# Cross attention of a Perceiver block: values stationary and probabilities streaming, context taken relative to its last row, probabilities normalised before they are mixed, tail reordered

## The diff under test

The context is transposed and reduced by its last row (`nclT` is minus that row, transposed), so keys and values are those of the difference; the last key and the last value (`kl`, `vl`) are added back, the key as the bias of the copy that writes `kT`, the value as a column when the mixed result is taken. As the probabilities are normalised first and so sum to one, the last row needs no product of its own: `last_row`, `lastpv`, `vb` and its way through DRAM go. Mixing has the values (128 x 64) as stationary operand and the transposed probabilities (128 columns) as moving one; it writes the two halves of the partitions in turn. The result is already transposed, so the attention output is not transposed again (`out_t` goes); a mask (`headsel`) and a sum over the four heads of a group pick each head's own block. GpSimd (POOL) splits it into its two parts once per four batches. The first four output projections move into the last step. Elsewhere the last row's value product is one of 32 columns beside that of its key, and the memsets of `clT_hi` and `clT_lo` go.

```diff
-OUT_BANK = (0, 1, 2, 3, 4, 0, 1, 2)
+OUT_BANK = (6, 7, 0, 1, 2, 3, 2, 3)
...
-            sp.wait_ge(s["vl_ready"], 1)
-            sp.dma_start(vl_dram.rearrange("h b g d -> b g h d"),
-                         vl[:].rearrange("b (g h d) -> b g h d", g=NG, h=HG)).then_inc(s["vl_out"], 16)
-            sp.wait_ge(s["vl_out"], 16)
-            for h in range(HG):
-                src = vl_dram[h:h + 1].rearrange("o b g d -> o (b g d)").to_broadcast([S, B * NG * DX])
-                sp.dma_start(vb[h * S:(h + 1) * S].rearrange("p b g d -> p (b g d)"), src).then_inc(s["vb_in"], 16)
...
+            def attn_split(t):
+
+                cols = bass.ds(t * P, P)
+                pool.wait_ge(s["attn_ready"], (t + 1) * BT)
+                nc.gpsimd.tensor_tensor(xT_hi[:, :, cols], attnT[:, :, cols], ones[:].rearrange("p (k c) -> p k c", k=KD), ALU.mult)\
+                  .then_inc(s["at_hi_ready"], 1)
+                pool.wait_ge(s["at_hi_ready"], t + 1)
+                nc.gpsimd.tensor_tensor(xT_lo[:, :, cols], attnT[:, :, cols], f32(xT_hi[:, :, cols]), ALU.subtract).then_inc(s["at_lo_ready"], 1)
...
+                if r == 1 and not (isinstance(j, int) and j == 0):
+                    attn_split(j - 1)
...
-                nc.scalar.activation(cT_hi[:].rearrange("p k c -> p (k c)"), ps[:, WORK], ACT.Copy).then_inc(s["cT_hi_ready"], 1)
+                for k in range(KD):
+                    ins = nc.scalar.activation(cT_hi[:, k], ps[:, WORK, k * KC * P:(k + 1) * KC * P], ACT.Identity,
+                                               bias=nclT[:, k, bass.ds(n, 1)])
+                ins.then_inc(s["cT_hi_ready"], 1)
...
-                                               bias=bk[:, m:m + 1])
+                                               bias=kl[:, m, bass.ds(n, 1)])
...
-                nc.vector.tensor_tensor(cT_lo[:].rearrange("p k c -> p (k c)"), ps[:, WORK],
-                                        f32(cT_hi[:]).rearrange("p k c -> p (k c)"), ALU.subtract).then_inc(s["cT_lo_ready"], 1)
+                for k in range(KD):
+                    ins = nc.vector.scalar_tensor_tensor(cT_lo[:, k], ps[:, WORK, k * KC * P:(k + 1) * KC * P], nclT[:, k, bass.ds(n, 1)],
+                                                         f32(cT_hi[:, k]), ALU.add, ALU.subtract)
+                ins.then_inc(s["cT_lo_ready"], 1)
...
-            def last_row(b, par, early):
+            def normalise(b, par):
 
                 dve.wait_ge(s["probs_ready"], b * NG + NG)
+                nc.vector.reciprocal(rsum[:], sums[par][:]).then_inc(s["rsum_ready"], 1)
+                dve.wait_ge(s["rsum_ready"], b + 1)
+                for g in (2, 0):
+                    pair = probs[:, g:g + 2, 0:KC * P]
+                    nc.vector.tensor_tensor(pair, pair, rsum[:, g:g + 2].unsqueeze(2).to_broadcast([P, 2, KC * P]), ALU.mult)\
+                      .then_inc(s["norm_ready"], 1)
+
+            def take(n, early=False):
+
+                dve.wait_ge(s["o_ps"], n + 1)
                 if not early:
-                    dve.wait_ge(s["o_scaled"], b - 1)
-                nc.vector.reciprocal(rsum[par][:], sums[par][:])
-                if not early:
-                    dve.wait_ge(s["o_taken"], b - 1)
-                nc.vector.tensor_tensor(lastpv[par][:], vb[:, bass.ds(b, 1)].rearrange("p o g d -> p (o g) d"),
-                                        probs[:, :, SK - 1:SK].to_broadcast([P, NG, DX]), ALU.mult).then_inc(s["lastpv_ready"], 1)
-
-            def take(n, par, early):
-
-                dve.wait_ge(s["o_ps"], n + 1)
-                dve.wait_ge(s["lastpv_ready"], n + 1)
-                if not early:
-                    dve.wait_ge(s["o_scaled"], n - 1)
-                for h in range(HG):
-                    hp = slice(h * S, (h + 1) * S)
-                    own = ps[hp, OB, 0:NG * GW].rearrange("p (g h d) -> p g h d", g=NG, h=HG)[:, :, h]
-                    ins = nc.vector.tensor_tensor(osum[par][hp], own, lastpv[par][hp], ALU.add)
-                ins.then_inc(s["o_taken"], 1)
-
-            def normalise(n, par, tile, r):
-
-                dve.wait_ge(s["o_taken"], n + 1)
-                for h in range(HG):
-                    hp = slice(h * S, (h + 1) * S)
-                    dst = attn[r * S:(r + 1) * S, bass.ds(tile, 1)].rearrange("p o (g h d) -> p (o g) h d", g=NG, h=HG)[:, :, h]
-                    ins = nc.vector.tensor_tensor(dst, osum[par][hp], rsum[par][hp].unsqueeze(2).to_broadcast([S, NG, DX]), ALU.mult)
-                ins.then_inc(s["o_scaled"], 1)
+                    dve.wait_ge(s["attn_ready"], n)
+                for k in range(KD):
+                    nc.vector.scalar_tensor_tensor(own[:, k].rearrange("p h q -> p (h q)"), ps[:, OB, k * P:(k + 1) * P],
+                                                   vl[:, k, bass.ds(n, 1)], headsel[:].rearrange("p h q -> p (h q)"),
+                                                   ALU.add, ALU.mult).then_inc(s["o_taken"], 1)
+                dve.wait_ge(s["o_taken"], n * KD + KD)
+                nc.vector.tensor_reduce(attnT[:, :, bass.ds(n * S, S)], own[:].rearrange("p k h q -> p k q h"), AX.X, ALU.add)\
+                  .then_inc(s["attn_ready"], 1)
 
             def probs_t(b):
                 dve.wait_ge(s["pT_ps"], b * 2 + 1)
                 nc.vector.tensor_copy(probsT[:, 2:4].rearrange("p g c k -> p (g c k)"), ps[:, 5]).then_inc(s["pT_dve"], 1)
 
-            def step(b, par, tile, r, n=None, last=False):
+            def step(b, par, first=False, second=False, last=False):
 
                 maxima(b)
                 if not last:
                     ctx_lo(b + 1)
-                if n == 0:
-                    dve.wait_ge(s["vb_in"], 64)
-                if n is None or n >= 2:
-                    normalise(b - 2, par, tile, r)
-                if n != 0:
-                    take(b - 1, 1 - par, n is not None and n < 3)
-                last_row(b, par, n is not None and n < 2)
+                if not first:
+                    take(b - 1, second)
+                normalise(b, par)
                 if not last:
                     last_key(b + 1)
-                probs_t(b)
+                    probs_t(b)
...
-            out_lo(0)
-            out_lo(1)
-            normalise(B - 2, 0, TT - 1, BT - 2)
-            take(B - 1, 1, False)
-            normalise(B - 1, 1, TT - 1, BT - 1)
             dve.wait_ge(s["xb_ready"], 1)
 
-            def first_norm(t):
-                norm_stats(t, t + 1, s["x1_ready"], lambda t: t + 1)
+            def first_norm(t, meanwhile=None):
+                norm_stats(t, t + 1, s["x1_ready"], lambda t: t + 1, meanwhile)
                 xnt_of[0] = xnt[t]
                 tile_norm(t)
 
             add_cross(0)
             add_cross(1)
-            first_norm(0)
-            out_lo(2)
-            out_lo(3)
+            first_norm(0, lambda: (probs_t(B - 1), add_cross(2), take(B - 1)))
+            for t in range(3, 6):
+                add_cross(t)
             dve.wait_ge(s["rope_in"], 48)
             dve.wait_ge(s["bva_ps"], 1)
             nc.vector.tensor_tensor(bout[:], ps[:, 5, 0:D], bout[:], ALU.add).then_inc(s["bout_ready"], 1)
             tile_lo(0)
-            add_cross(2)
-            add_cross(3)
             first_norm(1)
-            for t in range(TT // 2, TT):
-                add_cross(t)
+            add_cross(6)
+            add_cross(7)
             for c in range(QKC):
...
-                for g in range(NG):
+                for k in range(KD):
                     for c in range(KC):
-                        ins = nc.tensor.matmul(ps[:, OB, g * GW:(g + 1) * GW], probsT[:, g, c], v[par][:, c, g * GW:(g + 1) * GW],
-                                               start=c == 0, stop=c == KC - 1)
+                        for e in range(2):
+                            g = 2 * k + e
+                            ins = nc.tensor.matmul(ps[HALF[e], OB, k * P:(k + 1) * P], v[par][:, c, g * GW:(g + 1) * GW], probsT[:, g, c],
+                                                   start=c == 0, stop=c == KC - 1)
                 ins.then_inc(s["o_ps"], 1)
...
-                pe.wait_ge(s["probs_ready"], b * NG + NG)
                 if first:
                     pe.wait_ge(s["q_ready"], 2 * KD)
                 for g in (2, 3, 0, 1):
+                    if g % 2 == 0:
+                        pe.wait_ge(s["norm_ready"], b * 2 + (1 if g else 2))
                     if g == 0 and not first:
-                        pe.wait_ge(s["o_taken"], b)
+                        pe.wait_ge(s["o_taken"], b * KD)
                     for c in range(KC):
...
-            def out_t(n):
-
-                for k in range(KD):
-                    for i in range(4):
-                        ins = nc.tensor.transpose(ps[:, 7 - k, i * P:(i + 1) * P], attn[:, n * 4 + i, k * P:(k + 1) * P], ident[:])
-                    ins.then_inc(s["oT_ps"], 1)
-
             def project_out(t):
```

(123 more changed lines are left out.)

## The computation

```python
# x (32, 32, 256), context (32, 257, 256), 16 heads of 16
q, k, v = heads(LN(x) @ wq.T + bq), heads(ctx @ wk.T + bk), heads(ctx @ wv.T + bv)
attn = softmax(einsum('bhqd,bhkd->bhqk', q, k) / 4)          # 257 keys per row
x = x + merge(einsum('bhqk,bhkd->bhqd', attn, v)) @ wo.T + bo
x = x + self_attention(LN(x))                                 # 16 heads of 64, rotary, 32 rows
x = x + moe_ffn(LN(x))                                        # 64 routed experts, top 8, and 2 shared
```

## Where the time went without the edit

| what | value |
| --- | --- |
| time, median of 3 runs (lowest to highest) | 679.0 us (672.83 to 679.4) |
| profiled execution: time, span | 674.77 us, 673.0 us |
| busy over the span: PE, DVE, ACT, POOL | 639.9, 488.7, 337.4, 347.0 us |
| busy from 60 to 220 us (steps of cross attention): PE, DVE, ACT, POOL | 160.00, 116.02, 97.65, 54.69 us |
| granted PE clock, 0 to 60 us and 60 to 220 us (share of full speed) | 0.94 and 1.00 |
| start of the scores in two steps that follow each other, by the chain that ended last | 126.01 and 133.28 us |
| last maxima of cross attention end; first rotary product of self attention starts | 259.18 and 278.79 us |

### Profiler output for the unedited kernel

One profiled execution on the slowest core, in us unless ns is written; L12 is line 12 of the kernel. 1 busy time (PEld: TensorE's weight loads), 2 busy tenths in 40 slices (PEclk: granted clock), 3 DMA queues, 4 the chain that ended last, 5 costly groups with the idle time before them and its releaser, 6 DMA issues.

```text
span 673.0 us, 13218 instructions
## 1 busy us (share of the span) xinstructions
PE 639.9 (95%) x4270; PEld 551.6 (82%) x4270; DVE 488.7 (73%) x1033; ACT 337.4 (50%) x750; POOL 347.0 (52%) x376
## 2 busy tenths in 40 slices
PE   4899999999999999979999999799999999999997
PEld 4789999899999988767888878778888888888885
DVE  6557776677678887898777797757477777777773
ACT  3646666665665665144334355556444444444441
POOL 2442332232236572346755569017777777777950
PEclk9979999999999999999999999899999999999999
DMA  6611212111121100110000000001785565555501
GB/s 197 182 52 47 59 51 55 47 62 55 47 62 53 41 17 1 45 34 1 1 1 0 0 17 23 27 1 47 169 199 143 140 146 144 142 142 141 133 1 62
DMA packets 38542, 46.87 MB, mean 70 GB/s; under 512 B 6810, under 2 KB 29940, under 8 KB 38260
## 3 DMA queue, kind: packets, MB, share of 16 engines
q1 hardware_dynamic: 38516, 46.54, 26.2%
HBM read 45.18 MB, written 1.34 MB: 69 GB/s over the span
## 4 chain that ended last, share of the span: by engine, by line
PE 79%; DVE 11%; ACT 4%; DMA 2%; issue 2%; SPq 1%; DVEq 0%; ACTq 0%
PE ps L1246 19%; PE ps L1247 18%; PE ps L1248 18%; PE ps L1324 9%; PE ps L1314 5%; PE ps L1338 4%; PE ps L1283 2%; ACT sc L686 2%; PE ps L1476 1%; PE ps L1466 1%; DMA c_raw<-in_ctx 1%; DVE rsin L994 1%; DVE rcos L989 1%; DMA w_raw<-in_L_xattn_wq 1%; DVE pTd L1024 1%
## 5 line engine op out<-in xcount | busy, mean ns | idle before, releaser
L1176 DVE TENSOR_TENSOR h_lo<-hid,h_hi 128x512 fp32r<-128x512 f32 x80 | 73.1, 952 | 59.4 <-ACT h_hi L778 59.4
L491 POOL TENSOR_TENSOR w_hi<-w_raw,ones 128x256 fp32r<-128x256 f32 x80 | 75.9, 949 | 69.7 <-PE ps L1248 69.3
L398 POOL TENSOR_TENSOR qd<-q,halfmask 128x256 f32<-128x256 f32 x32 | 23.2, 725 | 149.6 <-PE ps L1314 131.0
L493 POOL TENSOR_TENSOR w_lo<-w_raw,w_hi 128x256 fp32r<-128x256 f32 x80 | 84.0, 1050 | 6.3
L778 ACT ACTIVATE h_hi<-hid 128x512 fp32r<-128x512 f32 x80 | 46.3, 624 | 80.9 <-PE ps L1248 78.6
L1192 DVE TENSOR_TENSOR hid<-hid,cwb 128x512 f32<-128x512 f32 x64 | 71.4, 1154 | 1.2 <-ACT hid L768 0.6
L594 ACT ACTIVATE probs<-ps,nmax 128x257 f32<-128x257 f32 x128 | 59.1, 475 | 26.2 <-DVE nmax L868 26.2
L768 ACT ACTIVATE hid<-ps,hbias 128x512 f32<-128x512 f32 x80 | 55.0, 689 | 31.4 <-PE ps L1248 27.4
L1324 PEld LDWEIGHTS ps<-v,probsT 128*128 128x128 f32 x512 | 61.2, 196 | 11.6 <-issue 10.4
L479 POOL TENSOR_TENSOR rot<-rcos,rbias 128x512 f32<-128x512 f32 x28 | 36.5, 1303 | 64.0 <-DVE rcos L989 64.0
L1246 PE MATMUL ps<-xT_hi,w_hi 128*128 128x512 f32 x160 | 63.3, 396 | 4.4 <-ACT sc L686 3.2
(11 more groups left out here) (222 smaller groups left out, 1698.5 us busy)
## 6 DMA issues: line engine op xcount, KB each, us to landing
cwb<-cw_scratch SPq DMA_DIRECT2D x64, 256.0 KB, 3.9
c_raw<-in_ctx SPq DMA_DIRECT2D x32, 256.0 KB, 2.6
w_raw<-in_L_ffn_w SPq DMA_DIRECT2D x64, 128.0 KB, 3.4
wraw<-in_L_attn_qkv_w SPq DMA_DIRECT2D x24, 128.0 KB, 2.1
w_raw<-in_L_ffn_sw SPq DMA_DIRECT2D x16, 128.0 KB, 2.4
resid<-in_x SPq DMA_DIRECT2D x2, 512.0 KB, 4.0
vb<-vl_scratch SPq DMA_DIRECT2D x4, 256.0 KB, 5.0
w_raw<-in_L_attn_qkv_b SPq DMA_DIRECT2D x1, 1024.0 KB, 7.8
```

What stands on the lines that cost most here:

```text
L491: nc.gpsimd.tensor_tensor(hi, raw, one, ALU.mult).then_inc(s["ffn_hi_ready"], 1)
L493: return nc.gpsimd.tensor_tensor(lo, raw, f32(hi), ALU.subtract)
L1176: nc.vector.tensor_tensor(h_lo[par][:, cols], hid[par][:, cols], f32(h_hi[par][:, cols]), ALU.subtract)\
```

## Measured

The kernel now needs 0.74% less time.

The changed kernel takes 672.48 us (median of 14 runs, 670.03 to 673.55) against 678.42 us (14 runs, 672.68 to 682.66) before: a ratio of 0.9926, 95% interval 0.9898 to 0.9955. It is faster by 0.7%, 6 us, where 17 us were forecast; the time lies outside the range given.

What follows compares the result with a forecast made beforehand. TensorE, without idle time from 60 to 220 us, was taken to bound a cross attention step (7.27 us). Savings of 9 us in the steps, 4 in the head and 4 in the tail, sum 17, gave 661 us, range 650 to 671.

Steps and rivals of the forecast that it cites:

- mixing would fall to about 1 us: In each cross attention step, mixing's 16 records were to take about 1.0 us on TensorE instead of 2.00.
- most of this would be hidden behind VectorE: Of about 0.9 us TensorE gives up per step, most was not expected to arrive: keys wait for the context's low part.
- The head: Start of the kernel: the 1 MB value row broadcast no longer precedes the context load; 4 us with the slower clock.
- The tail: Last maxima to first rotary product: four transposed output blocks and their splitting leave the path; 4 us of 19.6.
- 9 us from the steps: Cross attention loop: a step of 7.0 us instead of 7.27, counted as 0.3 us over each of 31 steps.
- The first part of that sum: New step, maxima to keys: two maxima 1.29, low part 0.75 and signals 0.1, together 2.14 us.
- The rest: New step on TensorE: values and keys 2.9, transposes 0.9, context 0.5, first pair of scores 0.55; together 4.85 us.
- The low part: VectorE's low part of the context, after both maxima: two instructions take some 0.75 us, against 0.68 for one.
- the other side: Cross attention: normalising and taking, slowed by GpSimd, delay transposes; step 7.5 us, total 686 us; slower by over 1%: 0.04.
- 0.76 us per product: Normalising on VectorE: about 0.76 us per instruction, falling while TensorE makes keys and values, ready in time.

## Afterwards

### Why the prediction was wrong

**Main cause.** The faster mixing does not shorten a step of the changed kernel, because the next products of TensorE, keys and values, wait for the low part of the context, which VectorE makes after both maxima. From the start of the maxima to the first of these products it was 2.13 us before the change (243.83 to 245.96 us) and is 2.13 us after it (122.42 to 124.55 us). Before, mixing filled that time; after, mixing takes 1.09 us instead of 2.00 and TensorE stands idle for 0.72 us per step. Over the 21 steps from batch 2 to batch 23 a step took 7.34 us before and 7.35 after. With the low part moved between the two maxima, and nothing else touched, the kernel took 660.26 us instead of 672.48, and a step 6.85 us.

**What held.** That mixing would fall to about 1 us was read from a group of self attention with the same form, and it did. That most of this would be hidden behind VectorE was forecast, and by this mechanism. The Trainium skill, in "TensorE: Matmul & The Clock Gate", part 3 on packing small matmuls, has matmuls at different tile positions overlap. The trace is in line with it: 16 records with 128 moving columns take 1.09 us in the two halves, where the transposes, which move as many columns through the whole array, take 1.04 us for 8. No run has this mixing with the halves one after the other, so the overlap itself is not shown apart.

The head, from the start to the maxima of batch 2, was put at 4 us and gave 4.3: the value row's broadcast through DRAM is gone, and TensorE waits no more for the context, 2.9 us before. It was not that alone. From batch 0 to batch 1 the maxima came 3.3 us closer together; from batch 1 to batch 2 another 2.9 us, and there the granted clock was 0.69 (32 to 40 us) and 0.89 (40 to 48 us) before and 1.00 after; the first maxima start 1.85 us later than before, which the forecast did not have. The tail, from the last maxima to the first rotary product, was put at 4 us and gave 3.6, for the transposed output blocks that leave it. But 1.6 us of this come with the new mixing: with the old mixing put back the tail took 18.87 us, against 17.24, and 20.82 before. No run took one part of the head or the output blocks away alone.

**The step that failed: 9 us from the steps.** The forecast added up the new step as 7.0 us, compared it with a measured 7.27 and counted 0.3 us for each of 31 steps. The steps did not get shorter: 21 of them gave +0.25 us and the seven behind them +2.2. The first part of that sum, maxima to keys, was 2.14 us and came out at 2.13, by luck: two maxima 1.29, low part 0.75 and signals 0.1 are 1.21, 0.87 and 0.05 in the trace. The rest was put at 4.85 us and is 5.16: keys and values 2.96 (put at 2.9), transposes 0.88 (0.9), context 0.57 (0.5), and from the first pair of scores to the maxima 0.75 us, which was put at 0.55. This last term is the mis-sized one, with 0.2 of the missing 0.3 us. None of these four terms changes with the kernel. Before they were 2.95, 0.87, 0.56 and 0.76 us, up to the maxima at 251.10:

```profile
245.96 0.36 PE L1246 MATMUL ps<-cT_hi,wT_hi 128*128 128x256 f32 x1
...
248.91 1.03 PE L1338 MATMUL ps<-ident,probs 128*128 128x128 f32 x8
...
249.78 0.63 PE L1283 MATMUL ps<-ident,c_raw 128*128 128x128 f32 x4
...
250.34 1.14 PE L1314 MATMUL ps<-kT,qd 64*128 64x258 f32 x8
```

So the 9 us were the error of a part that both kernels share, put into the new step alone. The only term that could differ was the start of keys after the maxima. The forecast had it at 2.14 us, beside 2.10 us in the trace of before (243.83 to the weight load at 245.93), which says zero gain, not 9 us.

**A size inside it.** The low part was put at 0.75 us; as two instructions with the last row added it takes 0.87, against 0.68 for one. With one instruction in place of two, which leaves the subtraction of the last row out, the changed kernel took 665.14 us and a step 7.16 us. So the 0.2 us of slack that VectorE had before went into the subtraction of the last row. The other way round, with the new mixing alone put into the kernel before, which keeps its one instruction, a step fell from 7.34 to 7.17 us and the kernel took 670.51 us, 2 us less than with the whole change. The new mixing alone gives 3.5 us over the 21 steps and 1.1 us over the seven behind them; the rest of the change takes all of it back, and 2.5 us more. With the old mixing alone put back into the changed kernel it took 678.41 us.

**The piece that was seen but given to the other side.** Normalising slowed by GpSimd was named as the way to a slower kernel, and partly it came. In the seven steps from batch 23 to 30 GpSimd makes the rotated bias; the normalising products take 1193 ns each there, 821 ns as the mean from 60 to 220 us, the second transposes wait, and the seven steps take 53.4 us instead of 51.2.

```profile
L881 DVE TENSOR_TENSOR probs<-probs,rsum 128x512 f32<-128x512 f32 x44 | 34.3, 821 | 0.7
...
L881 DVE TENSOR_TENSOR probs<-probs,rsum 128x512 f32<-128x512 f32 x14 | 16.2, 1193 | 0.2
```

With those pieces left out these steps took 52.0 us, so they cost 1.4 of the 2.2 us; where GpSimd splits attention values a step still took 7.71 us. The Trainium skill, in "SBUF — State Buffer", section "Who interferes with whom", says that a VectorE instruction with two SBUF inputs contends with a GpSimd instruction that reads SBUF. The trace agrees: with the pieces left out the pair took 1.30 us in a step in which GpSimd stood still beside it, and 2.39 us beside the splitting, whose instructions read SBUF. The forecast took 0.76 us per product from a row of self attention and did not look at what GpSimd does in the last eight steps.

**The sum.** Head -4.3, 21 steps +0.25, seven steps +2.2, tail -3.6: -5.4 us at the first rotary product, where the forecast had -17 (which from 679 us gives 662; 661 was stated). That this is near the -5.9 us between the medians is in part chance, as the next paragraph shows.

**What stays open.** The two profiled executions differ by only 1.5 us in span (673.0 and 671.5), since from the first rotary product on the one after takes 4 us longer. The granted TensorE clock has more slow stretches there. The windows of the changed kernel:

```profile
296.00:304.00 8.00, 6.40 (x29) 5.71 (x30) 7.43 (x13) 3.27 (x6) 0.43 (x1) 0.79 0.00 0
...
440.00:448.00 8.00, 8.00 (x28) 6.49 (x27) 3.94 (x8) 4.37 (x7) 1.47 (x2) 0.68 0.01 3
```

The columns are TensorE, weight loads, VectorE, ScalarE and GpSimd busy, then the clock. Before, both windows stand at 1.00, and the one at 424 to 432 us at 0.79. Over all windows from 272 us on, what the granted clock lacks (1 less the clock, times 8 us) adds up to 1.7 us before and 7.7 us after, an estimate that is enough for the 4 us. These stretches also differ between executions of one kernel: the kernel before took 672.49 us at a mean granted clock of 0.995 and 682.31 us at 0.979. At the same clock, 0.990, it took 674.97, 675.8 and 675.83 us, and the changed kernel 671.65 to 673.34 us (five runs, median 672.01), some 3.8 us apart. By this comparison, an estimate, 2 us of the 5.9 us between the medians go with the clock. That a shorter cross attention moves these stretches, or makes more or fewer of them, was not tried.

### What to carry to other kernels

When two engines hand work to each other in a loop, don't add up a new period and compare it with the old one: find the first event that the change can move, here the start of keys, and take its offset in the old trace against its offset in the new. What both loops share then cancels, with its rounding. A busy share of 100% hides how close the next wait is: ahead of cutting TensorE work, look at when its next operand was ready, here 0.2 us before it was wanted, and move the instruction that makes it forward first. And compare executions at the same granted clock before a difference of a few us between medians is explained.

### What was not expected of the hardware

Taking an instruction on two 128x256 halves with a per-partition column (475 ns each, 0.87 us for both) in place of one on 128x512 (681 ns) costs 0.19 us; 0.07 was forecast. A pair of in-place SBUF products on VectorE took 1.29 us alone and 2.3 to 2.4 us beside GpSimd products of 128x256; a GpSimd instruction grew there from 0.73 to 1.06 us, so both engines paid. And a VectorE instruction on four columns took 1.59 us instead of 0.17: it started 0.25 us after a GpSimd memset of 128x2048 and ended within 0.03 us of it. The maxima behind it then came 1.4 us later. That the memset held it is read from this one timeline and was not tested apart.
